# Four projection chunks in flight at the head, ScalarE's Silu in place of tanh and a VectorE product, and a new order of steps

## The edit

At the head four chunks of K are in flight instead of two, each with its own PSUM bank; the split parts of a chunk's two halves share one place, so that the second half is split once TensorE has done the fourth unit of that chunk (`half_done`). The `warm` steps leave the order. In the FFN, ScalarE writes Silu of the gate product, GpSimd multiplies that by the up scale row, and VectorE has one product fewer for each batch and no halving of the row. The order of steps is new on all five queues.

```diff
 SCHEDULE = {
     "tensor": """
-project.0-1 project.8-9 warm.0 project.2 project.10 project.3 warm.1 project.11 project.4-7 project.12-15 turn1.0
...
-project.167-175 turn3.2 project.176-191 turn_u.0 turn_g.0 scores1.2 gate.0 turn_probs1.2 turn3.3 pv1.2 scores1.3 up.0
-turn_u.1 turn_probs1.3 turn_g.1 pv1.3 gate.1 turn_inter.0 down.0 up.1 turn_g.2 turn_u.2 gate.2 up.2 turn_g.3 turn_u.3
-gate.3 up.3 turn_inter.1 down.1 turn_inter.2 down.2 turn_inter.3 down.3
+project.0 project.8 project.1 project.9 project.16-17 project.2 project.10 project.18 project.24-26 project.3 turn1.0
+project.11 project.19 scores0.0 project.27 project.4-7 project.12-15 project.20 turn_probs0.0 project.21-23
...
+project.149-153 scores1.1 project.154-159 turn_probs1.1 project.160 turn3.2 project.161 pv1.1 project.162-175 turn3.3
+project.176-191 turn_u.0 turn_g.0 scores1.2-3 turn_probs1.2 gate.0 pv1.2 turn_probs1.3 turn_g.1 up.0 pv1.3 gate.1
+turn_u.1 turn_inter.0 down.0 up.1 turn_g.2 turn_u.2 gate.2 up.2 turn_g.3 turn_u.3 gate.3 turn_inter.1 up.3 down.1
+turn_inter.2 down.2 turn_inter.3 down.3
 """,
     "vector": """
...
-turn_probs1.1 weights.21 pv1.1 weights.22 scales.0 weights.23 halve.0 codes.1 scales.1 scores1.2 turn_probs1.2 gate.0
-pv1.2 scores1.3 halve.1 silu.0 turn_probs1.3 scale_i.0 pv1.3 codes.2 gate.1 scales.2 down.0 codes.3 scales.3 gate.2
-silu.1-2 scale_i.1 gate.3 scale_i.2 silu.3 down.1 scale_i.3 down.2-3
...
+turn_probs1.1 norm3.3 codes.0 weights.21 pv1.1 weights.22 scales.0 weights.23 codes.1 gate_down.0 scales.1 scores1.2-3
+turn_probs1.2 gate.0 pv1.2 turn_probs1.3 silu.0 pv1.3 scale_i.0 gate.1 codes.2 scales.2 down.0 codes.3 scales.3 gate.2
+silu.1 scale_i.1 silu.2 gate.3 scale_i.2 silu.3 down.1 scale_i.3 down.2-3
 """,
     "scalar": """
...
-mean4.1 project.167 project.175 weights.23 norm4.1 turn3.2 project.183 scale_g.0 scale_u.0 project.191 turn_u.0
-turn_g.0 scale_g.1 scores1.2 turn_probs1.2 turn3.3 gate.0 scale_u.1 mean4.2 scores1.3 turn_probs1.3 norm4.2 turn_u.1
-turn_g.1 scale_i.0 mean4.3 turn_inter.0 norm4.3 scale_g.2 scale_u.2 turn_g.2 turn_u.2 gate.1 scale_g.3 gate.2
-scale_u.3 turn_g.3 turn_u.3 scale_i.1 gate.3 turn_inter.1 scale_i.2 turn_inter.2 scale_i.3 turn_inter.3
+ctxT.0 first.0 first.2 ctxT.1 first.4 ctxT.2 first.6 ctxT.3-5 first.1 ctxT.6 turn1.0 ctxT.7 first.3 ctx.0 project.7
...
+weights.21 turn3.2 weights.22 mean4.1 project.167 weights.23 norm4.1 turn3.3 project.175 project.183 scale_u.0
+scale_g.0 project.191 turn_g.0 scores1.2 scale_u.1 turn_probs1.2 scale_g.1 scores1.3 turn_u.0 gate.0 turn_probs1.3
+mean4.2 turn_g.1 norm4.2 mean4.3 scale_i.0 gate.1 turn_inter.0 turn_u.1 norm4.3 scale_g.2 scale_u.2 turn_g.2 turn_u.2
+scale_g.3 scale_u.3 gate.2 turn_g.3 turn_u.3 scale_i.1 gate.3 turn_inter.1 scale_i.2 turn_inter.2 scale_i.3
+turn_inter.3
 """,
     "gpsimd": """
...
-silu.1-2 gate.3 silu.3 down.1-2
...
+load_ffn.0 load_ffn.2 var4.1 codes.1 gate.0 var4.2 silu.0 codes.2 var4.3 gate.1 codes.3 down.0 silu.1 gate.2 silu.2
+gate.3 silu.3 down.1-2
 """,
     "sync": """
-ctxT.0 first.0 ctxT.1 first.2 first.1 ctxT.2-3 first.3 ctxT.4-7 x.0 bias.0 w.2 ctx.0 x.1 small.0 w.3 x.2 ctx.1 w.4
...
+ctxT.0 first.0 first.2 ctxT.1 first.4 ctxT.2 first.6 ctxT.3 x.0 ctxT.4-5 first.1 ctxT.6-7 first.3 bias.0 first.5
+first.7 ctx.0 x.1 small.0 w.4 ctx.1 w.5 up.0 down.0 ctx.2 w.6 x.2 w.7 x.3 w.8-10 ctx.3 w.11-14 row.0 w.15-17 row.1
+w.18-23 ii.0 row.2-4 store.0-7
 """,
...
+        HEAD = 4
+        head_raw = [w_raw[:, n // NH, n % NH * HALF:(n % NH + 1) * HALF] for n in (0, 4, 1, 5, 2, 0, 3, 1)]
+        head_bank = [kg[:, 0, :], kg[:, 1, :], single[1][:, :], double[1][:, 0, :]]
+
+        def k_bank(i):
+
+            return head_bank[i] if i < HEAD else kg[:, i % 2, :]
+
+        def w_tile(parts, i, k):
+
+            if i < HEAD:
+                return parts[:, i // 2, i % 2 * 4 + k % 4, :]
+            return parts[:, i % 2, k, :]
+
+        def head_part(parts, i):
+
+            return parts[:, i // 2, i % 2 * 4:i % 2 * 4 + 4, :].rearrange("p k m -> p (k m)")
...
         def chunk_load(i):

-            return i // RAW + (i % RAW > 1)
+            return (i - HEAD) // RAW + 1
...
             def load_chunk(i):
-                if i >= RAW:
-
-                    if i < RAW + 2:
-                        for h in range(NH):
-                            sp.wait_ge(first_lo[NH * (i - RAW) + h], 1)
-                    else:
-                        sp.wait_ge(w_lo_done.sem, w_lo_done.at(i - RAW - 2))
+                if i < HEAD + RAW:
+
+                    for n in ((4, 6), (1, 3), (5, 7))[i - HEAD]:
+                        sp.wait_ge(first_lo[n], 1)
+                else:
+                    sp.wait_ge(w_lo_done.sem, w_lo_done.at(i - RAW - HEAD))
                 sp.dma_start(w_raw[:, i % RAW, :], w_chunks[i if i < KD else KD + g_part(i)[0]].rearrange("p k m -> p (k m)")).then_inc(w_loaded[i % RAW], 16)
...
             def load_first(n):
                 i, h = divmod(n, NH)
-                sp.dma_start(w_raw[:, i, h * HALF:(h + 1) * HALF], w_chunks[i].rearrange("p (h k) m -> h p (k m)", h=NH)[h]).then_inc(first_loaded[n], 16)
+                if n in (5, 7):
+
+                    sp.wait_ge(first_lo[n - 5], 1)
+                sp.dma_start(head_raw[n], w_chunks[i].rearrange("p (h k) m -> h p (k m)", h=NH)[h]).then_inc(first_loaded[n], 16)
...
             def scale_gate(b):
-                pool.wait_ge(gate_done.sem, gate_done.at(b))
-                pool.wait_ge(swu_halved, 1)
-                nc.gpsimd.tensor_tensor(gate_s[b], gate[b], swu_bc, ALU.mult).then_inc(gate_scaled.sem, 1)
+                pool.wait_ge(silu_done.sem, silu_done.at(b))
+                if b == 0:
+                    pool.wait_ge(row_loaded[3], 16)
+                nc.gpsimd.tensor_tensor(gate_s[b], silu_out[b], swu_bc, ALU.mult).then_inc(gate_scaled.sem, 1)
...
             def upper_first(n):
                 i, h = divmod(n, NH)
                 act.wait_ge(first_loaded[n], 16)
-                nc.scalar.activation(w_hi[:, i, 4 * h:4 * h + 4, :].rearrange("p k m -> p (k m)"), w_raw[:, i, h * HALF:(h + 1) * HALF],
-                                     ACT.Copy).then_inc(first_hi[n], 1)
+                if h == 1:
+                    act.wait_ge(half_done.sem, half_done.at(i))
+                nc.scalar.activation(head_part(w_hi, i), head_raw[n], ACT.Copy).then_inc(first_hi[n], 1)
...
             def upper_weights(i):
                 act.wait_ge(w_loaded[i % RAW], 16 * chunk_load(i))
-                act.wait_ge(chunk_done.sem, chunk_done.at(i - 2))
+                if i < HEAD + 2:
+                    act.wait_ge(chunk_done.sem, chunk_done.at(2 * (i - HEAD) + 1))
+                else:
+                    act.wait_ge(chunk_done.sem, chunk_done.at(i - 2))
...
-            def tanh_gate(b):
+            def silu_gate(b):
                 act.wait_ge(gate_done.sem, gate_done.at(b))
-                nc.scalar.activation(half_tanh[b], gate[b], ACT.Tanh, scale=0.5).then_inc(tanh_done.sem, 1)
+                nc.scalar.activation(silu_out[b], gate[b], ACT.Silu).then_inc(silu_done.sem, 1)
...
             def warm(count):
                 for _ in range(count):
-                    nc.tensor.matmul(single[1][:, 0:P], ones[:, :], ones[:, :], start=True, stop=True)
+                    nc.tensor.matmul(double[0][:, 0, 0:P], ones[:, :], ones[:, :], start=True, stop=True)
...
-                if i <= 1 and k % 4 == 0:
+                if i < HEAD and k % 4 == 0:
                     pe.wait_ge(first_hi[NH * i + k // 4], 1)
                 if k == 0:
-                    if i > 1:
-                        pe.wait_ge(w_lo_done.sem, w_lo_done.at(i - 2))
-
-                    if 2 <= i < KD + 2:
+                    if i >= HEAD:
+                        pe.wait_ge(w_lo_done.sem, w_lo_done.at(i - HEAD))
+
+                    if HEAD <= i < HEAD + 2:
+                        pe.wait_ge(kT_lo_done.sem, kT_lo_done.at(i - HEAD))
+                    elif HEAD + 2 <= i < KD + 2:
                         pe.wait_ge(kT_lo_done.sem, kT_lo_done.at(i - 2))
                     elif i >= KD + 2:
                         pe.wait_ge(gT_done.sem, gT_done.at(i - KD - 2))
-                if i <= 1:
+                if i == 0:
                     pe.wait_ge(ctxT_hi_done.sem, ctxT_hi_done.at(k))
...
-                nc.tensor.matmul(bank, w_hi[:, i % 2, k, :], of_hi, start=(k == 0), stop=False)
-                if i <= 1:
+                nc.tensor.matmul(bank, w_tile(w_hi, i, k), of_hi, start=(k == 0), stop=False)
+                if i == 0:
                     pe.wait_ge(ctxT_lo_done.sem, ctxT_lo_done.at(k))
-                nc.tensor.matmul(bank, w_hi[:, i % 2, k, :], of_lo, start=False, stop=False)
-                if i <= 1 and k % 4 == 0:
+                nc.tensor.matmul(bank, w_tile(w_hi, i, k), of_lo, start=False, stop=False)
+                if i < HEAD and k % 4 == 0:
                     pe.wait_ge(first_lo[NH * i + k // 4], 1)
```

(88 more changed lines are left out.)

17 lines of the change are left out of this document (4 added, 13 removed).

## What the kernel has to compute

```python
x = x + tanh(g_xattn[0]) * xattn0(layernorm(x), ctx)        # softmax(q k^T) k, no projection
x = x + tanh(g_ffn[0]) * lora_ffn(layernorm(x))             # 8 routed LoRA heads, rank 16
x = x + tanh(g_xattn[1]) * xattn1(layernorm(x), ctx)        # Q = text Wq + bq, K = ctx Wk + bk
x = x + tanh(g_ffn[1]) * quant_ffn(layernorm(x))
# quant_ffn, with x in bf16:
gate_out = quant_gemm(qg, sg, w_gate, s_wgate)              # 1024 -> 512
up_out = quant_gemm(qu, su, w_up, s_wup)                    # 1024 -> 512
inter = clip(silu(gate_out) * up_out, -10, 10)              # bf16
out = quant_gemm(*dynamic_quant(inter, inv_inter), w_down, s_wdown)
```

## Where the time went without the edit

| what | value |
|---|---|
| time before, median of 3 runs | 195.84 us (195.35 to 220.15) |
| time of the profiled execution | 194.77 us |
| span of its slowest core (core 5) | 192.8 us (cores 190.5 to 192.8) |
| PE, PEld busy in the span | 177.8 us (92%), 150.0 us (78%) |
| DVE, ACT, POOL busy | 131.3 us (68%), 110.8 us (57%), 54.5 us (28%) |
| chain that ended last, by engine | PE 79%, DVE 11%, DMA 4%, ACT 3% |
| longest wait of PE | 2.8 us, for the high part of the first half chunk |

### Its profile

The page is one execution under the profiler, slowest core; times in us unless marked ns, Lnnn a source line. Parts: engine busy times, 40 slices in busy tenths (PEclk is TensorE's granted clock), DMA queues, the critical chain, the costliest instruction groups (busy, mean ns, idle before and its releaser), DMA issues.

```text
span 192.8 us, 3057 instructions; the slowest of 8 cores (190.5 to 192.8 us)
## 1 busy us (share of the span) xinstructions
PE 177.8 (92%) x1172; PEld 150.0 (78%) x1172; DVE 131.3 (68%) x224; ACT 110.8 (57%) x194; POOL 54.5 (28%) x65
## 2 busy tenths in 40 slices
PE   7499999999999999999999999999999987887780
PEld 7378788898889878999999999999999763444330
DVE  0369567767784684764656545549999478999864
ACT  4265471575358419615366556466598869777530
POOL 2000160114007813000015000114060236978490
PEclk9969999999999999999999999999999999999998
DMA  6898999761630069256698697999000000020025
GB/s 91 210 316 280 279 277 312 289 247 14 262 111 0 3 123 202 92 121 208 236 141 222 98 204 161 250 249 309 9 2 2 3 0 0 2 109 3 0 112 214
DMA packets 12590, 27.76 MB, mean 144 GB/s; under 512 B 1696, under 2 KB 4768, under 8 KB 12576
## 3 DMA queue, kind: packets, MB, share of 16 engines
q1 hardware_dynamic: 9968, 24.43, 41.6%
q0 software_dynamic: 2608, 3.15, 11.0%
HBM read 28.62 MB, written 2.10 MB: 159 GB/s over the span
## 4 chain that ended last, share of the span: by engine, by line
PE 79%; DVE 11%; DMA 4%; ACT 3%; issue 1%; POOL 1%; SPq 0%; DVEq 0%
PE kg L652 15%; PE kg L658 15%; PE kg L655 15%; PE single L717 4%; PE single L684 4%; PE double L800 4%; DMA w_raw<-in_w_chunks_dram 4%; PE double L664 3%; PE double L758 3%; DVE sm L992 3%; DVE kT_room L1000 2%; PE double L696 2%; PE single L664 2%; PE double L698 2%; PE double L697 2%; PE double L826 2%
## 5 line engine op out<-in xcount | busy, mean ns | idle before, releaser
L652 PE MATMUL kg<-kT_parts,w_parts 128*128 128x256 f32 x128 | 37.2, 291 | 0.0
L658 PE MATMUL kg<-kT_parts,w_parts 128*128 128x256 f32 x128 | 36.2, 283 | 0.0
L655 PE MATMUL kg<-kT_parts,w_parts 128*128 128x256 f32 x128 | 36.2, 283 | 0.0
L854 DVE TENSOR_TENSOR w_parts<-w_raw,w_parts 128x1024 fp32r<-128x1024 f32 x22 | 28.2, 1281 | 11.4 <-ACT w_parts L490 11.3
L652 PE MATMUL kg<-ctxT_parts,w_parts 128*128 128x512 f32 x64 | 27.0, 423 | 2.8 <-ACT w_parts L468 2.8
L658 PE MATMUL kg<-ctxT_parts,w_parts 128*128 128x512 f32 x64 | 25.7, 401 | 0.0
L655 PE MATMUL kg<-ctxT_parts,w_parts 128*128 128x512 f32 x64 | 25.6, 400 | 0.0
L490 ACT ACTIVATE w_parts<-w_raw 128x1024 fp32r<-128x1024 f32 x22 | 23.2, 1053 | 4.1 <-PE kg L658 3.9
L401 POOL TENSOR_SCALAR var_eps<-sq_sum 128x1 f32<-128x1 f32 x12 | 2.8, 237 | 79.2 <-ACT deviations L552 79.1
L655 PEld LDWEIGHTS kg<-kT_parts,w_parts 128*128 128x128 f32 x128 | 24.5, 191 | 0.2
L652 PEld LDWEIGHTS kg<-kT_parts,w_parts 128*128 128x128 f32 x128 | 24.5, 191 | 0.2
(11 more groups left out here) (195 smaller groups left out, 373.4 us busy)
## 6 DMA issues: line engine op xcount, KB each, us to landing
w_raw<-in_w_chunks_dram SPq DMA_DIRECT2D x22, 512.0 KB, 6.8
ctxT_raw<-in_ctx_T_dram SPq DMA_DIRECT2D x8, 256.0 KB, 8.3
xs<-in_x_dram SPq DMA_DIRECT2D x4, 512.0 KB, 14.0
ctx_raw<-in_ctx_dram SPq DMA_DIRECT2D x4, 512.0 KB, 8.1
out_dram<-xs SPq DMA_DIRECT2D x8, 256.0 KB, 2.1
w_raw<-in_w_chunks_dram SPq DMA_DIRECT2D x4, 256.0 KB, 8.0
ctx_raw<-in_w_gate_T_dram POOLq DMA_DIRECT2D x1, 1024.0 KB, 11.6
wuT<-in_w_up_T_dram POOLq DMA_DIRECT2D x1, 1024.0 KB, 21.1
```

Source lines behind the costliest of these rows:

```text
L652: nc.tensor.matmul(bank, w_hi[:, i % 2, k, :], of_hi, start=(k == 0), stop=False)
L655: nc.tensor.matmul(bank, w_hi[:, i % 2, k, :], of_lo, start=False, stop=False)
L658: ins = nc.tensor.matmul(bank, w_lo[:, i % 2, k, :], of_hi, start=False, stop=(k == KD - 1))
L854: nc.vector.tensor_tensor(w_lo[:, i % 2, :, :].rearrange("p k m -> p (k m)"), w_raw[:, i % RAW, :], w_hi[:, i % 2, :, :].rearrange("p k m ...
```

## Expected

The prediction took TensorE to bound the kernel nearly to its end, with VectorE tighter from 160 to 170 us. It summed 195.8 - 1.1 - 1.0 - 0.4 + 0.3 to about 193.6 us, range 190.8 to 196.0 us.

## Measured

Change in run time: +0.85%.

The changed kernel took 196.69 us in the median of 5 runs (196.21 to 196.85), and the kernel before, on the same chip, 195.35 us in its 5 runs. The ratio is 1.0085, with a 95% interval of 1.0049 to 1.012: slower by 0.85%, and past the upper end of the range, 196.0 us. (Before's highest run, 220.15 us, was disturbed and is left out of the ratio.)

What follows compares the result with a forecast made beforehand.

Steps and rivals of the forecast that it cites:

- - 1.0: FFN, 160 to 170 us where VectorE is tighter: about two VectorE products of 0.68 us go, saving some 1.0 us.
- - 1.1: Head: the two `warm` steps held 0.70 and 0.44 us of the chain, all taken as saved, together 1.1 us.
- No gain from the clock: Head: the low clock follows the wait before the first unit, which stays, so no gain was forecast from it.
- - 0.4: FFN: batch 1's transpose between the last gate and up products hides its copy, saving 0.4 us.
- + 0.3: FFN: Silu and GpSimd product in series, plus a 1.28 us table load, mostly in ScalarE idle time, costing 0.3 us.
- The strongest way to the other side: FFN: table load and longer Silu chain cost 1.3 + 0.6 us, reordering opens TensorE waits; about 197.5 us.
- Its third part: In the case for about 197.5 us: the reordered weave opens 2 us of waits in the full part of TensorE.
- the three FFN terms: FFN: 1.0 us saved by VectorE's lost work, 0.4 us by the moved transpose, 0.3 us cost for Silu's chain and load.

## Afterwards

### Why the prediction was wrong

The change made the kernel slower by 0.85% (interval 0.49% to 1.2%), 196.69 us, where 193.6 us and a small gain were forecast.

**The main cause is a collision of VectorE with GpSimd that the new order brings about.** In the changed kernel a VectorE instruction on 128 x 2 numbers, 0.17 us elsewhere, takes 2.10 us on all 8 cores, since it is issued 0.05 us after GpSimd starts a product of 2.13 us, and it ends when that does. In the kernel before it was issued 0.15 us ahead of the same product and took 0.22 us. TensorE then waits 2.6 us ahead of the transposes of batch 2, and on six of the eight cores its granted clock, 1.00 from 155 to 165 us, shows 0.83 over 165 to 175 us; on the slowest core the next gate product takes 3.60 us, where cores at full clock take 1.90 us. With one wait added, which lets GpSimd begin only once VectorE has its two numbers, the small instruction took 0.17 us again and the kernel went from 1.0085 to 1.001 of the time before (0.9981 to 1.0038): about 1.5 us of the 1.7 us. (The two ratios are from two calls, each against its own runs of the kernel before; their intervals don't meet.) With tanh and its product put back into the new order the collision stayed (2.11 us), so the order causes it, and not Silu. It is in keeping with the Trainium skill, SBUF — State Buffer, section "Who interferes with whom": VectorE and GpSimd share one pair of ports, and where a tensor_scalar in a 2-port mode meets a GpSimd instruction, whichever issues first has the pair for its whole length and the other fully blocks. The trace agrees: 2.10 us, ending with GpSimd's product, and in before the one that came first ran in 0.22 us. That the instruction runs in such a mode is not shown by any trace here.

**The step that failed** is the term "- 1.0": VectorE loses a product of 0.68 us a batch, about two of them in the stretch that it bounds. Beside it a cost was missing from the sum.

- *The product wasn't on the path.* Where it said that two products lie in the stretch VectorE bounds, the chain of waits of the kernel before says otherwise. Behind the last reduction of batch 3 it goes through ScalarE, with VectorE's product beside it at 172.89 and 174.91 us, off the chain:

```profile
172.16 0.17 DVE sm L994
172.34 0.02 issue
172.36 1.15 ACT w_room L571
173.51 0.52 ACT kT_room L586
174.03 1.04 ACT w_room L575
175.07 0.92 ACT w_room L580
...
176.03 3.63 PE double L800 x16
```

  On none of the 8 cores does that chain hold the product or the halving. In the kernel with the added wait, core 2's VectorE is busy 8.36 us from 165 to 175 us, where before's slowest core had 9.76 us: the work is gone, and what came of it is idle time. The tail of TensorE's work behind the last projection is the same, 46.8 us in before and 46.6 to 46.9 us on seven of eight cores with the wait. In the new order the product would have been on the path: with tanh and the product put back there, all 8 chains held it for three batches, and the kernel took 1.0164 of the time before, against 1.0085. So Silu took back a cost that the new order had opened, about 1.5 us, and gave nothing against the kernel before.
- *The missing cost is the collision.* The durations were taken from before as if they would keep, and nothing in the sum asked when GpSimd's products would start against VectorE's instructions in the new order. A shift of 0.2 us between the two, from 0.15 us behind the small instruction to 0.05 us ahead of it, turned 0.22 into 2.10 us.

The other terms:

- *"- 1.1" for the two `warm` steps.* Right in kind, too large. With the new head and the new order up to the last two chunks, and the end as before, the kernel took 0.9967 of the time before (0.9947 to 0.9987), about 0.6 us. Part of the difference is in the reading: the 0.70 us for the first step is from the one core whose granted clock was 0.66 there. On the other cores of before a step holds 0.44 or 0.45 us of the chain, two steps on five cores, one on core 1 and none on core 7. The rest wasn't tried. "No gain from the clock" held: on the slowest core of both profiles it is 0.66 from 10 to 15 us, and on the other seven it was 1.00 already.
- *A cost that wasn't in the sum.* The change also moves the transposes of the last batch's input to the second attention, 1.04 us, to where TensorE has no gap. That move alone cost 0.4 us in the medians (0.9967 to 0.9985, intervals overlapping, so likely and not shown).
- *"- 0.4" for the transpose between the last gate and up products.* No run did it alone. With the collision away, the new order and Silu together gave nothing over the head with the moved transposes (1.001 against 0.9985, overlapping), so this term and the "- 1.0" came to about zero with their costs.
- *"+ 0.3" for the serial chain and the table load.* About right in size, wrong in kind: it was expected mostly in idle time of ScalarE. The load of 1.28 us lies on the chain of all 8 cores of the changed kernel, and on those of the kernel with the wait; core 2 of the latter:

```profile
150.95 0.91 ACT kT_room L611
151.86 0.02 issue
151.88 1.28 ACT L617
153.16 0.01 issue
153.17 0.57 ACT kT_room L617
```

  In before TensorE leads the chain there until 157.3 us. Being on the chain isn't its cost: the reduction behind the first gate product's result starts 14.05 us after the last projection matmul in the changed kernel (core 2), and 13.85 us in before (core 5). That gives an estimate of 0.2 us, from one core of each. The Trainium skill, ScalarE: Activation LUTs, section "What ACT_TABLE_LOAD costs", has about 1283 ns for such a load; the trace agrees, with 1.28 us.
- *The strongest way to the other side* had 197.5 us, nearly the time that came, but by luck. Table load and Silu fall as its main cause: with tanh instead of Silu in the new order the kernel was slower still, 1.0164 (1.0117 to 1.0212). Its third part, waits opened in TensorE by the new order, did come (2.6 us), through the collision.

Told as steps from one kernel to the next: head - 0.33%, moved transposes + 0.2%, the rest of order and Silu + 0.25%, collision with its wait and clock + 0.75%. They add up to the measured + 0.85% (but for rounding) because each is the difference of two ratios, so the sum proves nothing. Only the first and the last are shown by intervals that stand clear. How the rest divides stays open. A candidate, which no run took away by itself: VectorE's product of batch 2 took 1.84 us on all 8 cores of the changed kernel and of the kernel with the wait, beside GpSimd's, against 1.22 us in before; and that of batch 3 2.13 us on core 2 with the wait, against 1.72 us.

Against the forecast, 2.2 us less than before, the outcome is 3.9 us off by the ratio. By the same steps that is some 1.5 us for the collision, 1.6 us for the three FFN terms together (forecast - 1.1, came to + 0.5), 0.5 us for the head and 0.4 us for the moved transposes, 4.0 us with rounding.

### What to carry to other kernels

Work taken off an engine is worth what its rows hold in the chain of waits, not what they hold in its busy time: look the very instruction up in the chain before giving it a price. Where VectorE and GpSimd run side by side, compare the starts of the small VectorE instructions on the path with those of the large GpSimd ones: a lead of 0.15 us in one order says nothing of the next, and a lead of 0.01 to 0.03 us decided as well as one of 0.15. A wait that keeps the large one behind costs little (here it gave back 1.5 us). Put work that can slip, such as transposes for later, where TensorE has gaps and not where it is full.

### What the runs showed of the hardware

- A VectorE instruction on two numbers a partition can be held for a whole GpSimd product: TENSOR_SCALAR 128x2 took 0.17 us alone and 2.10 us when issued 0.05 us after a GpSimd product of 2.13 us; it took 1.25 us when issued 0.04 us after one of 1.26 us. Issued 0.01 to 0.03 us ahead of such a product, on all 8 cores of three kernels, it took 0.17 us.
- Others are held too: VectorE's product of two SBUF tiles (128x1024) took 1.22 us by itself and 2.13 us when issued 1.09 us into GpSimd's product, which ended 1.07 us before it. It goes the other way round as well: a GpSimd instruction on one number a partition took 1.05 us for 0.19 us, ending within 0.06 us of such a VectorE product. Not every form is held: TENSOR_REDUCE (2.29 us), RECIPROCAL (0.17 us) and SCALAR_TENSOR_TENSOR with an input in PSUM (1.41 us for two) took the same beside GpSimd's products as without.
- A wait of TensorE of 2.6 us was followed by a lower granted clock on six of eight cores and not on the other two, in the same program and execution. With the wait cut to 0.66 us one core of eight still lost it at the next batch (a gate product of 3.55 us), and two others had lost it ahead of that wait, over 160 to 165 us, with no longer tail.
